# Two-layer attention kernel: row maxima seeded from their unmasked half, transposes of the maxima's parts at a step's end, their copies on ScalarE

## The chip, the core and the metric

The kernel runs on one core of a Trainium2 chip. The metric is the device time of one execution in microseconds, taken as the median of the runs; smaller is better. A core has TensorE (PE in the profile; PEld is its weight load), VectorE (DVE), ScalarE (ACT), GpSimd (POOL) and SyncE (SP), each with its own queue of instructions that it works through in order, and semaphores by which one engine waits for another.

## The reference

Input is `x` of 2 x 1024 x 128. It passes through attention, a feed-forward product with 4-bit weights and a low-rank addition, a second attention and the same feed-forward, each on a layer norm and each added to `x`. Both attentions have 16 heads of 8 channels and are causal (the first has 4 key-value heads, shared by four query heads each). The core of both is the same:

```python
scores = jnp.einsum('bhqd,bhkd->bhqk', q, k) / jnp.sqrt(jnp.float32(HD))
scores = jnp.where(causal[None, None], scores, -jnp.inf)
attn = jax.nn.softmax(scores, axis=-1)
ctx = jnp.einsum('bhqk,bhkd->bhqd', attn, v)
out = ctx.transpose(0, 2, 1, 3).reshape(Bx, Tx, C)
return out @ Wo + bo
```

The softmax takes each query row's maximum away before the exponential. That maximum is what the change is about.

## The kernel before, in words

**Groups and steps.** Heads are worked off in fours. Two layers, two batches and four fours of heads per batch make 16 groups. For one group the kernel goes through 12 steps (`NSTEP`), and each step has four positions j = 0 to 3, one per head (`J`). All engines run the same loop over groups N = -1 to 16 and steps t = 0 to 11, each doing its own part, so the order of the work on an engine is the order in which this loop is written, and engines meet only through semaphores.

**Scores of group N.** In step t, position j, TensorE multiplies a 128-key tile with the queries of one half of the sequence into a bank of PSUM (L1008). ScalarE takes the exponential of it (L650) into `probs`. Steps 0 to 7 are the later half of the queries (half 1, eight key tiles), steps 8 to 11 the earlier (half 0, four key tiles). Width falls from 512 columns to 384, 256 and 128 at steps 5, 6, 7 and again at 9, 10, 11, where the causal edge cuts the tile; in the steps that touch the edge GpSimd zeroes the part above it (L543). Three score banks are in rotation (`S_RING`): a score product waits until the exponential three positions back has read its bank. Two steps later the probabilities are multiplied with the values (`product`, L960, f32, at the end of a step on TensorE) and summed in one bank, which ScalarE copies out when a half is through (`copy_ctx`, L618: half 1 at step 9, half 0 at step 1 of the next group); TensorE transposes that (L939, steps 10 and 3, behind j = 1) and VectorE divides by the sum (L768 to L775).

**Maxima of group N+1, at the same time.** The scores must carry the negative maximum in before they are multiplied, so the maxima of the next group are found during the steps of this one. In step t, position j, TensorE also multiplies a 128-query tile with up to 512 keys (L1016) into one of three other banks (`M_RING`), and VectorE reduces it. `MAX_STEPS` says which tile T, which first key, which width, and whether the causal mask is added: masked pieces go through one custom operation that adds the mask, takes the maximum and is followed by a short read of the accumulator into `top` (L847); plain pieces are a reduction into `top_lo` (L852). Query tiles 4 to 7 have a plain half (keys 0 to 511) and a masked half. A max product waits until the reduction three positions back has read its bank. After step 7 VectorE takes the larger of `top` and `top_lo` for tiles 4 to 7 (L869).

**From the maxima to the queries.** GpSimd splits each maximum into three bf16 parts (`split_max`, L510 to L516: for half 1 at step 8, for half 0 at step 0 of the next group). TensorE transposes the parts into bank 7 (`transpose_parts`, L931) and VectorE copies them out as `top_partsT` (`copy_parts`, L759); both happen in steps 8 and 1 (`PARTS_AT`), the transposes behind j = 1, the copy behind j = 3. SyncE sends them by four small DMAs into three extra rows of the queries (`send_max_rows`, L376). TensorE waits for these rows at step 0 (half 1) and step 8 (half 0) of the group that uses them.

**Side work.** In a few groups the projections, layer norms and feed-forward of other chunks of tokens ride along (`SIDE`). A piece of it is done on TensorE behind j = 1 of its step and uses bank 7 too, so it waits for whoever reads that bank last. At steps 2 and 9, the steps behind those of the parts, there is a piece in groups 4, 5, 8, 9 and 12 (and at step 9 of N = -1). I call the groups without such pieces plain.

Group N = -1 is a start-up in which only maxima and side work are done; group 15 has no maxima of a next group.

Of the kernel before, what the change touches and what calls it, by code (L numbers as in the profile page):

```python
# [7 lines left out]
BF16 = mybir.dt.bfloat16  # L8
# [4 lines left out]
P = 128  # L13
# [52 lines left out]
MAX_STEPS = [(7, CHUNK, 4 * P, True), (4, 0, CHUNK, False), (5, 0, CHUNK, False), (6, 0, CHUNK, False),  # L66
             (7, 0, CHUNK, False), (6, CHUNK, 3 * P, True), (5, CHUNK, 2 * P, True), (4, CHUNK, P, True),
# [79 lines left out]
def hybrid(nc, x, w0, w1, cols, rows, ffn_w, ffn_aT, ffn_b, tables, out):  # L147
    ctx = ExitStack()
    with ctx:
# [88 lines left out]
        max_scores, max_done, top_done, top_step = sem("max_scores"), sem("max_done"), sem("top_done"), sem("top_step")  # L238
# [169 lines left out]
        def _(pool):  # L408
# [93 lines left out]
            def split_max(G, c):  # L502
# [3 lines left out]
                if c == 0:  # L506
                    pool.wait_ge(max_done, PER * (G + 1))
                else:
                    pool.wait_ge(top_done, G + 1)
# [38 lines left out]
        def _(act):  # L548
# [71 lines left out]

            for i in range(PER_BATCH):
                copy_xnT(0, i, HEAD_BANK["ln_T"][i])
# [12 lines left out]
            for N in range(-1, GROUPS + 1):  # L635
                for t in range(NSTEP if N < GROUPS else TAIL_STEPS):
                    u = N * NSTEP + t
                    if not 0 <= N < GROUPS:
                        if t == 1 and N == GROUPS:
                            copy_ctx(N - 1, 0)  # L640
                        for j in range(J):
                            side(u, j)
# [4 lines left out]
                    for j in range(J):  # L647
# [3 lines left out]
                                             ACT.Exp, scale=SCALE).then_inc(exp_done, 1)  # L651
                        if j == J - 1 and t == 1 and N > 0:
# [7 lines left out]
        def _(dve):  # L660
# [92 lines left out]
            def copy_parts(G, c):  # L753

                dve.wait_ge(parts_psum, halves(G, c))
                if G > 0:

                    dve.wait_ge(max_rows[c], G * 16 * J)
                nc.vector.tensor_copy(top_partsT[c][:, :], bank[X_BANK][0:J * PARTS, 0:CHUNK // 2].bitcast(BF16)) \  # L759
                    .then_inc(partsT_done, 1)  # L760

# [72 lines left out]
            for N in range(-1, GROUPS + 1):  # L834
                for t in range(NSTEP if N < GROUPS else TAIL_STEPS):
# [3 lines left out]
                    for j in range(J):  # L839
                        if N + 1 < GROUPS:  # L840
# [4 lines left out]
                            dve.wait_ge(max_scores, m + 1)  # L845
                            if diagonal:
                                nc.vector.tensor_tensor_reduce(  # L847
                                    masked[:, m % M_RING, 0:w], bank[MAX_BANK + m % M_RING][:, 0:w],
                                    causal[:, CHUNK - w:CHUNK], 1.0, LOWEST, ALU.add, ALU.max,
# [5 lines left out]
                        if j == J - 1 and t == PARTS_AT[1] and 0 <= N < GROUPS:  # L855
                            copy_parts(N, 0)
                        if j == J - 1 and t == PARTS_AT[0] and N + 1 < GROUPS:
                            copy_parts(N + 1, 1)
# [6 lines left out]
                    if t == 7 and N + 1 < GROUPS:  # L865

                        k = (N + 1) % BUFS
                        dve.wait_ge(max_done, (N + 1) * PER + (t + 1) * J)
# [216 lines left out]
```

## Time and profile before

| what | value |
|---|---|
| median of 3 runs (621.46 to 623.68) | 622.38 us |
| the profiled execution's own time | 620.93 us |
| its span, first to last instruction | 619.2 us |
| busy: TensorE, VectorE, ScalarE, GpSimd | 531.6, 482.8, 393.0, 240.2 us |
| granted TensorE clock, mean | 0.960 of full speed |
| chain that ended last, by engine | TensorE 58%, VectorE 18%, GpSimd 7%, ScalarE 6%, DMA 4% |

The span leaves out some 1.8 us of the execution that lie around it. TensorE's busy time counts overlapping products, so 86% does not say that it is at its limit; what it waits for inside a step is read from the timeline. The two shares that look high, TensorE and VectorE, are means over steps that have different limits.

### The profile page before, as it was taken

To read this page: it belongs to the slowest core of one execution; us is meant where nothing else is said; L and a number is where in the kernel's file an instruction comes from. 1 tells how busy PE (TensorE), PEld (TensorE's weight loads), DVE (VectorE), ACT (ScalarE), POOL (GpSimd) and SP (SyncE) were. 2 spreads that over 40 slices of the span, in tenths; PEclk is the share of its full clock that TensorE was granted. 3 is DMA by queue.
4 is the path that set the end of the run, shared out by engine and by line. 5 is a ranking of instruction groups with operands and counts; after the bars stand their busy time and mean duration, and the time that the engine had idled before them with its cause. 6 is when DMAs were issued, how large, how long until landed. Compare 5 with 4: busy or idle time off the path is not lost.

```text
span 619.2 us, 11132 instructions
## 1 busy us (share of the span) xinstructions
PE 531.6 (86%) x3610; PEld 219.4 (35%) x3658; DVE 482.8 (78%) x1657; ACT 393.0 (63%) x909; POOL 240.2 (39%) x419
## 2 busy tenths in 40 slices
PE   3346999999999989999699989999699989999975
PEld 2212323333334443443233443443233344333234
DVE  6978889888988878788598888788688988888223
ACT  1301577676767678687476778677566786676851
POOL 6126872222222362795113164587203151313132
PEclk9759799999999999999899999999999999999995
DMA  6252121101010100312220200312320201200001
GB/s 198 102 163 51 40 83 50 49 2 50 3 49 2 50 2 19 83 45 87 67 78 3 78 1 18 100 43 72 100 70 11 75 22 27 68 3 2 2 1 34
DMA packets 17513, 31.04 MB, mean 50 GB/s; under 512 B 2192, under 2 KB 12976, under 8 KB 15472
## 3 DMA queue, kind: packets, MB, share of 16 engines
q1 hardware_dynamic: 16480, 29.07, 15.8%
q10 hardware_dynamic: 976, 1.27, 0.7%
q8 instruction: 29, 0.48, 0.3%
q14 instruction: 28, 0.23, 0.1%
HBM read 19.45 MB, written 7.34 MB: 43 GB/s over the span
## 4 chain that ended last, share of the span: by engine, by line
PE 58%; DVE 18%; POOL 7%; ACT 6%; DMA 4%; issue 4%; SPq 2%; ACTq 0%; POOLq 0%
PE bank L960 17%; PE bank L1008 16%; PE bank L1016 14%; DVE masked L847 6%; ACT probs L650 4%; DVE top_lo L852 3%; PE bank L883 3%; PE bank L939 2%; PE bank L924 2%; PE bank L877 2%; DMA qg<-top_partsT 2%; DVE bn L663 2%; PE bank L931 1%; DMA scratch_q<-qk_parts 1%; DMA kg<-scratch_k 1%
## 5 line engine op out<-in xcount | busy, mean ns | idle before, releaser
L650 ACT ACTIVATE probs<-bank 128x512 f32<-128x512 f32 (+3 forms) x768 | 330.4, 495 | 150.8 <-PE bank L1008 129.0
L847 DVE CUSTOM_DVE_ANT_0 masked<-bank,causal 128x256 bf16<-128x256 f32 (+3 forms) x512 | 226.5, 486 | 81.8 <-PE bank L1016 81.0
L1016 PE MATMUL bank<-kg,qg 125*128 125x512 bf16 (+3 forms) x768 | 245.0, 334 | 36.1 <-DMA kg<-scratch_k 17.7
L1008 PE MATMUL bank<-qg,kg 128*128 128x512 bf16 (+3 forms) x720 | 221.9, 328 | 4.0 <-ACT probs L650 0.9
L543 POOL TENSOR_SCALAR_AFFINE_SELECT probs<-probs 128x512 f32<-128x512 f32 x128 | 81.7, 638 | 263.4 <-ACT probs L650 263.0
L852 DVE TENSOR_REDUCE top_lo<-bank 128x1 f32<-128x512 f32 x256 | 161.9, 681 | 11.4 <-PE bank L1016 10.5
L960 PE MATMUL bank<-probs,vg 128*32 128x512 f32 (+3 forms) x1536 | 163.9, 499 | 0.8 <-issue 0.8
L1008 PEld LDWEIGHTS bank<-qg,kg 128*128 128x128 bf16 x768 | 73.1, 98 | 183.8 <-ACT probs L650 118.4
L1016 PEld LDWEIGHTS bank<-kg,qg 125*128 125x128 bf16 x768 | 75.5, 99 | 74.9 <-issue 21.9
L960 PEld LDWEIGHTS bank<-probs,vg 128*32 128x32 f32 x1536 | 30.4, 108 | 56.0 <-issue 44.4
L847 DVE DVE_READ_ACCUMULATOR2_ANT top<- 128x1 f32 x512 | 41.8, 82 | 0.0
L431 POOL TENSOR_SCALAR rstd<-mean_var 128x4 f32<-128x4 f32 x16 | 3.7, 232 | 68.3 <-DVE mean_var L668 68.3
L301 POOL TENSOR_TENSOR rot<-rot,turn 128x512 f32<-128x512 f32 x24 | 30.1, 1277 | 0.0
L559 ACT COPY xnT<-bank 128x512 f32<-128x512 f32 x16 | 9.4, 590 | 28.5 <-PE bank L877 28.5
L939 PE MATMUL bank<-ident,ctxT 128*128 128x128 f32 x128 | 19.9, 278 | 8.3 <-ACT ctxT L618 4.1
L450 POOL TENSOR_TENSOR x_sb<-x_sb,rows_sb 128x512 f32<-128x512 f32 x16 | 20.2, 1270 | 16.6 <-ACT xn L577 7.5
L931 PE MATMUL bank<-ident,top_parts 128*12 128x128 bf16 x128 | 12.5, 221 | 14.1 <-POOL top_parts L516 14.1
L877 PE MATMUL bank<-ident,xn 128*128 128x128 f32 x64 | 12.4, 327 | 12.4 <-DVE xn L678 10.7
L924 PE MATMUL bank<-xnT,weights 128*128 128x512 f32 x32 | 18.9, 675 | 1.7 <-DVE top_partsT L759 1.2
L585 ACT ACTIVATE rot<-bank,cols_sb 128x512 f32<-128x512 f32 x12 | 8.3, 689 | 18.3 <-PE bank L924 18.3
L939 PEld LDWEIGHTS bank<-ident,ctxT 128*128 128x128 f32 x128 | 14.5, 140 | 15.2 <-issue 6.0
L577 ACT ACTIVATE xn<-x_sb,shift,rstd 128x128 f32<-128x128 f32 x40 | 19.7, 493 | 0.0
(69 smaller groups left out, 359.8 us busy)
## 6 DMA issues: line engine op xcount, KB each, us to landing
qg<-scratch_q SPq DMA_DIRECT2D x48, 192.0 KB
kg<-scratch_k SPq DMA_DIRECT2D x24, 192.0 KB
scratch_k<-qk_parts SPq DMA_DIRECT2D x8, 384.0 KB, 2.6
scratch_q<-qk_parts SPq DMA_DIRECT2D x8, 384.0 KB, 2.6
rot<-rot SPq DMA_DIRECT2D x24, 128.0 KB, 2.3
turn<-in_tables SPq DMA_DIRECT2D x2, 1024.0 KB, 9.8
qg<-top_partsT SPq DMA_DIRECT2D x128, 3.0 KB
x_sb<-in_x SPq DMA_DIRECT2D x4, 256.0 KB, 7.3
```

The source lines that it names most:

```text
L301: ns.tensor_tensor(rot[:, h, s, a, :], rot[:, h, s, a, :], turn[:, l, a, ts], ALU.mult).then_inc(turned[s], 1)
L450: nc.gpsimd.tensor_tensor(tiles(x_sb, i), tiles(x_sb, i), row4(name), ALU.add).then_inc(done, 1)
L543: nc.gpsimd.affine_select(out=p, in_=p, compare_op=ALU.is_ge, fill=0.0, base=0, pattern=[[0, J], [1, P]], channel_multiplier=-1).then_inc( ...
L650: nc.scalar.activation(probs[u % P_RING][:, j, 0:width(t)], bank[score_bank(e)[0]][:, 0:width(t)], ACT.Exp, scale=SCALE).then_inc(exp_done, 1)
L847: nc.vector.tensor_tensor_reduce(masked[:, m % M_RING, 0:w], bank[MAX_BANK + m % M_RING][:, 0:w], causal[:, CHUNK - w:CHUNK], 1.0, LOWEST, ...
L852: nc.vector.tensor_reduce(dst[:, T, j:j + 1], bank[MAX_BANK + m % M_RING][:, 0:w], AX.X, ALU.max).then_inc(max_done, 1)
L877: ins = nc.tensor.transpose(bank[b][:, P * t:P * (t + 1)], src[:, i + t, :], ident[:, :])
L924: nc.tensor.matmul(bank[b][:, :], weight(l, kind), xnT[:, i, :], start=True, stop=True).then_inc(proj[s], 1)
L939: ins = nc.tensor.transpose(bank[X_BANK][:, P * t:P * (t + 1)], ctxT[c][:, P * t:P * (t + 1)], ident[:, :])
L960: ins = nc.tensor.matmul(bank[O_BANK][VW * j:VW * (j + 1), CHUNK - w:CHUNK], vg[G % BUFS][:, kt, jk, :], probs[u % P_RING][:, j, 0:w], sta ...
L1008: nc.tensor.matmul(bank[sbank][:, 0:w], kg[k][:, jk, P * kt:P * (kt + 1)], qg[k][:, j, q0:q0 + w], start=True, stop=True).then_inc(scores, 1)
L1016: nc.tensor.matmul(bank[MAX_BANK + m % M_RING][:, 0:mw], qg[k1][0:MAX_ROW, j, P * T:P * (T + 1)], kg[k1][0:MAX_ROW, jk, key:key + mw], sta ...
```

## The change

Four things are changed. `MAX_STEPS` does the four plain halves first (tiles 7, 6, 5, 4 at steps 0 to 3), then the four masked halves (steps 4 to 7); the widths by step stay as they were. The masked operation of these four takes the plain half's maximum, a column of `top_lo`, as the value it starts from, in place of a constant, and the combination at the end of step 7 goes. The parts are transposed behind j = 3 of steps 8 and 1 and no longer behind j = 1. `copy_parts` moves from VectorE (end of steps 8 and 1) to ScalarE (behind j = 0 of steps 9 and 2). GpSimd's split of half 1 now waits for the last masked maximum itself.

```diff
-MAX_STEPS = [(7, CHUNK, 4 * P, True), (4, 0, CHUNK, False), (5, 0, CHUNK, False), (6, 0, CHUNK, False),
-             (7, 0, CHUNK, False), (6, CHUNK, 3 * P, True), (5, CHUNK, 2 * P, True), (4, CHUNK, P, True),
+MAX_STEPS = [(7, 0, CHUNK, False), (6, 0, CHUNK, False), (5, 0, CHUNK, False), (4, 0, CHUNK, False),
+             (7, CHUNK, 4 * P, True), (6, CHUNK, 3 * P, True), (5, CHUNK, 2 * P, True), (4, CHUNK, P, True),
...
-                    pool.wait_ge(top_done, G + 1)
+                    pool.wait_ge(max_done, PER * G + KT * J)
...
+            def copy_parts(G, c):
+                act.wait_ge(parts_psum, halves(G, c))
+                if G > 0:
+                    act.wait_ge(max_rows[c], G * 16 * J)
+                nc.scalar.copy(top_partsT[c][:, :], bank[X_BANK][0:J * PARTS, 0:CHUNK // 2].bitcast(BF16)) \
+                    .then_inc(partsT_done, 1)
...
+                            if N < 0 and t == PARTS_AT[0] + 1 and j == 0:
+                                copy_parts(N + 1, 1)
                             side(u, j)
...
+                        if j == 0 and t == PARTS_AT[1] + 1:
+                            copy_parts(N, 0)
+                        if j == 0 and t == PARTS_AT[0] + 1 and N + 1 < GROUPS:
+                            copy_parts(N + 1, 1)
...
+                            seed = LOWEST if key == 0 else top_lo[(N + 1) % BUFS][:, T, j:j + 1]
+                            if key != 0:
+                                dve.wait_ge(max_done, m - CT * J + 1)
                             if diagonal:
                                 nc.vector.tensor_tensor_reduce(
                                     masked[:, m % M_RING, 0:w], bank[MAX_BANK + m % M_RING][:, 0:w],
-                                    causal[:, CHUNK - w:CHUNK], 1.0, LOWEST, ALU.add, ALU.max,
+                                    causal[:, CHUNK - w:CHUNK], 1.0, seed, ALU.add, ALU.max,
                                     dst[:, T, j:j + 1]).then_inc(max_done, 1)
...
-                        if j == J - 1 and t == PARTS_AT[1] and 0 <= N < GROUPS:
-                            copy_parts(N, 0)
-                        if j == J - 1 and t == PARTS_AT[0] and N + 1 < GROUPS:
-                            copy_parts(N + 1, 1)
...
-                    if t == 7 and N + 1 < GROUPS:
-                        k = (N + 1) % BUFS
-                        dve.wait_ge(max_done, (N + 1) * PER + (t + 1) * J)
-                        nc.vector.tensor_tensor(top[k][:, CT:KT, :], top[k][:, CT:KT, :], top_lo[k][:, CT:KT, :], ALU.max) \
-                            .then_inc(top_done, 1)
...
+                        if j == J - 1:
+                            for at, G, cc in ((PARTS_AT[1], N, 0), (PARTS_AT[0], N + 1, 1)):
+                                if t == at and 0 <= G < GROUPS:
+                                    pe.wait_ge(*x_left[X_BANK])
+                                    x_left[X_BANK] = transpose_parts(G, cc)
                         if j == 1:
...
-                            for at, G, cc, transpose in ((PARTS_AT[1], N, 0, transpose_parts), (CTX_AT[1], N - 1, 0, transpose_ctx),
-                                                         (PARTS_AT[0], N + 1, 1, transpose_parts), (CTX_AT[0], N, 1, transpose_ctx)):
+                            for at, G, cc in ((CTX_AT[1], N - 1, 0), (CTX_AT[0], N, 1)):
```

How the change moves instructions, first on TensorE in step 8 of group 0: `bank3` to `bank5` hold scores, `bank0` to `bank2` the next group's max products, `bank7` the transposed parts, `bank6` the product with the values. Before:

```order
L1008 MATMUL bank5<-qg0,kg0 128x512
L1016 MATMUL bank2<-kg1,qg1 128x512
L1008 MATMUL bank3<-qg0,kg0 128x512
L1016 MATMUL bank0<-kg1,qg1 128x512
L931 MATMUL bank7<-ident16,top_parts1 12x128 x4
L1008 MATMUL bank4<-qg0,kg0 128x512
L1016 MATMUL bank1<-kg1,qg1 128x512
L1008 MATMUL bank5<-qg0,kg0 128x512
L1016 MATMUL bank2<-kg1,qg1 128x512
L960 MATMUL bank6<-probs2,vg0 32x256 x4
```

And with the change, where line numbers of this part are one lower:

```order
L1007 MATMUL bank5<-qg0,kg0 128x512
L1015 MATMUL bank2<-kg1,qg1 128x512
L1007 MATMUL bank3<-qg0,kg0 128x512
L1015 MATMUL bank0<-kg1,qg1 128x512
L1007 MATMUL bank4<-qg0,kg0 128x512
L1015 MATMUL bank1<-kg1,qg1 128x512
L1007 MATMUL bank5<-qg0,kg0 128x512
L1015 MATMUL bank2<-kg1,qg1 128x512
L930 MATMUL bank7<-ident16,top_parts1 12x128 x4
L959 MATMUL bank6<-probs2,vg0 32x256 x4
```

The four transposes now stand behind all eight products of the step, directly ahead of the product with the values.

On ScalarE the place is step 9 of the same group (`probs1`, width 384) and the copy of the finished half 1 (`ctxT1`). Before:

```order
L650 ACTIVATE probs1<-bank3 128x384
L650 ACTIVATE probs1<-bank4 128x384
L650 ACTIVATE probs1<-bank5 128x384
L650 ACTIVATE probs1<-bank3 128x384
L618 COPY ctxT1<-bank6 128x512
L650 ACTIVATE probs2<-bank4 128x256
```

With the change:

```order
L661 ACTIVATE probs1<-bank3 128x384
L627 COPY top_partsT1<-bank7 12x512
L661 ACTIVATE probs1<-bank4 128x384
L661 ACTIVATE probs1<-bank5 128x384
L661 ACTIVATE probs1<-bank3 128x384
L618 COPY ctxT1<-bank6 128x512
L661 ACTIVATE probs2<-bank4 128x256
```

The copy of the parts stands between the first and the second exponential, so three exponentials and the copy of `ctxT1` are behind it.

## Rows read from the trace of the kernel before

**Rows 1.** The page: the chain that ended last, by engine.

```profile
PE 58%; DVE 18%; POOL 7%; ACT 6%; DMA 4%; issue 4%; SPq 2%; ACTq 0%; POOLq 0%
```

**Rows 2.** Waits: engine line waited for: us in total, times, longest us.

```profile
DVE masked L847 <- PE bank L1016: 81.0, 121, 6.3
...
PE bank L931 <- POOL top_parts L516: 14.1, 16, 3.3
```

**Rows 3.** Timeline, TensorE, step 8 of group 13: start, duration, what, count, [idle before].

```profile
535.26 0.10 PEld L1008 LDWEIGHTS bank<-qg,kg 128*128 128x128 bf16 x1 [0.62 <-issue]
...
536.84 0.38 PE L931 MATMUL bank<-ident,top_parts 128*12 128x128 bf16 x4 [0.54 <-POOL top_parts L516]
537.16 0.39 PE L1008 MATMUL bank<-qg,kg 128*128 128x512 bf16 x1
...
538.70 0.10 PEld L1008 LDWEIGHTS bank<-qg,kg 128*128 128x128 bf16 x1 [0.41 <-ACT probs L650]
```

**Rows 4.** Timeline, TensorE, step 0 of group 14.

```profile
545.11 0.10 PEld L1008 LDWEIGHTS bank<-qg,kg 128*128 128x128 bf16 x1 [0.62 <-issue]
...
546.65 0.38 PE L1016 MATMUL bank<-kg,qg 125*128 125x512 bf16 x1
...
547.53 0.10 PEld L1008 LDWEIGHTS bank<-qg,kg 128*128 128x128 bf16 x1 [0.41 <-ACT probs L650]
```

**Rows 5.** Timeline, GpSimd and VectorE, around the start of step 8 of group 13.

```profile
534.87 0.64 POOL L543 TENSOR_SCALAR_AFFINE_SELECT probs<-probs 128x512 f32<-128x512 f32 x1 [1.11 <-ACT probs L650]
...
536.47 0.23 POOL L516 TENSOR_TENSOR top_parts<-rest,top_parts 128x16 bf16<-128x16 f32 x1
...
534.92 0.62 DVE L869 TENSOR_TENSOR top<-top,top_lo 128x16 f32<-128x16 f32 x1
```

**Rows 6.** Timeline, ScalarE and TensorE, steps 9 and 10 of group 13.

```profile
539.14 1.64 ACT L650 ACTIVATE probs<-bank 128x384 f32<-128x384 f32 x4 [0.47 <-PE bank L1008]
540.73 0.59 ACT L618 COPY ctxT<-bank 128x512 f32<-128x512 f32 x1
541.21 0.67 ACT L650 ACTIVATE probs<-bank 128x256 f32<-128x256 f32 x2
...
541.46 0.63 PE L939 MATMUL bank<-ident,ctxT 128*128 128x128 f32 x4 [0.25 <-ACT ctxT L618]
...
543.45 0.10 PEld L1008 LDWEIGHTS bank<-qg,kg 128*128 128x128 bf16 x1 [0.84 <-ACT probs L650]
```

**Rows 7.** Instruction groups by form, VectorE: busy us, mean ns of one.

```profile
L759 DVE COPY top_partsT<-bank 12x512 bf16<-12x512 bf16 x32 | 12.9, 403 | 2.9 <-PE bank L931 2.9
L732 DVE TENSOR_TENSOR x_sb<-bank,x_sb 128x512 f32<-128x512 f32 x16 | 11.0, 686 | 9.6 <-PE bank L883 9.6
...
L869 DVE TENSOR_TENSOR top<-top,top_lo 128x16 f32<-128x16 f32 x16 | 8.5, 529 | 0.5
...
L785 DVE SCALAR_TENSOR_TENSOR rot<-bank,cols_sb,turn 128x512 f32<-128x512 f32 x4 | 3.0, 746 | 3.0 <-PE bank L924 3.0
```

**Rows 8.** Timeline, VectorE and TensorE, step 5 of group 13.

```profile
530.05 0.08 DVE L847 DVE_READ_ACCUMULATOR2_ANT top<- 128x1 f32 x1
...
530.20 0.33 PE L1016 MATMUL bank<-kg,qg 125*128 125x384 bf16 x1
```

**Rows 9.** Timeline, ScalarE and TensorE, step 2 of group 4.

```profile
198.31 1.09 ACT L650 ACTIVATE probs<-bank 128x512 f32<-128x512 f32 x2
...
198.67 1.16 PE L883 MATMUL bank<-weights,xnT 128*128 128x128 f32 x8
```

**Rows 10.** Timeline, TensorE, step 9 of group 4.

```profile
222.86 0.66 PE L877 MATMUL bank<-ident,xn 128*128 128x128 f32 x4 [0.74 <-DVE top_partsT L759]
```

**Rows 11.** Timeline, TensorE, step 0 of group 7.

```profile
304.23 0.63 PE L1016 MATMUL bank<-kg,qg 125*128 125x512 bf16 x1 [5.19 <-DMA qg<-top_partsT]
```

**Rows 12.** Timeline, TensorE, steps 8 and 9 of the start-up N = -1.

```profile
61.55 0.59 PE L931 MATMUL bank<-ident,top_parts 128*12 128x128 bf16 x4 [3.29 <-POOL top_parts L516]
...
64.40 2.07 PE L924 MATMUL bank<-xnT,weights 128*128 128x512 f32 x2 [0.43 <-DVE top_partsT L759]
```

**Rows 13.** Timeline, ScalarE, group 15.

```profile
580.06 9.01 ACT L650 ACTIVATE probs<-bank 128x512 f32<-128x512 f32 x20
```

More of the change, by code:

```diff
@@ L237, in hybrid @@
         vg_ready = sem("vg_ready")
-        max_scores, max_done, top_done, top_step = sem("max_scores"), sem("max_done"), sem("top_done"), sem("top_step")
+        max_scores, max_done, top_step = sem("max_scores"), sem("max_done"), sem("top_step")
         parts_done, parts_psum, partsT_done = sem("parts_done"), sem("parts_psum"), sem("partsT_done")
@@ L751, in side @@
                     normalise(2 * l + 1, i)
[L753 to L760, printed above, removed]
             def finish_ctx(G, c):
@@ L1020, in _ @@
                                 product(u - PV_LAG)
-                            for at, G, cc, transpose in ((PARTS_AT[1], N, 0, transpose_parts), (CTX_AT[1], N - 1, 0, transpose_ctx),
-                                                         (PARTS_AT[0], N + 1, 1, transpose_parts), (CTX_AT[0], N, 1, transpose_ctx)):
+                            for at, G, cc in ((CTX_AT[1], N - 1, 0), (CTX_AT[0], N, 1)):
                                 if t == at and 0 <= G < GROUPS:
                                     pe.wait_ge(*x_left[X_BANK])
-                                    x_left[X_BANK] = transpose(G, cc)
+                                    x_left[X_BANK] = transpose_ctx(G, cc)
                             if u in SIDE:
```

## The prediction

> **What bounds the kernel now.** I read the chain of waits first: TensorE holds most of it [rows 1], so the question is what TensorE waits for inside a step. Then the table of waits: VectorE's masked maximum waits 81.0 us for max products, so VectorE, for all its busy time, is mostly waiting to be fed; and TensorE's transposes of the parts wait 14.1 us for GpSimd's split, 16 times [rows 2]. Then the timeline of a plain group, step by step. A step of full width works like this: a score product, its exponential, and only then the fourth score product, whose bank that exponential frees; the fourth max product (546.65, 1.54 behind the step's start [rows 4]) waits likewise for the first reduction. So the length of a step is set by latencies round TensorE, and each engine has idle time in it. Step 0 of group 14 has the widths of step 8 but no transposes and takes 547.53 - 545.11 = 2.42 us [rows 4]; step 8 of group 13 takes 538.70 - 535.26 = 3.44 [rows 3]. Of the 1.02 more, the transposes themselves are 537.16 - 536.84 = 0.32 and the rest, 0.70, is the stall for the split.
>
> **The change, part by part.** All terms are made against the profiled execution, 620.93 us (span 619.2 and 1.7 around it), which is 1.45 below the median of the runs.
>
> *a. Transposes behind j = 3 of step 8.* The split ends at 536.70, 1.44 behind the step's start [rows 5]; the last max product starts at 1.54 [rows 4], and the transposes come behind it. The wait goes, the 0.32 stays: 2.42 + 0.32 = 2.74, a gain of 0.70. The split itself does not begin earlier, although the combination of 0.62 us ahead of it goes: GpSimd's causal select runs until 535.51 and stands in front [rows 5]. Eight plain groups (0 to 3, 7, 11, 13, 14): **-5.6**. Groups 6 and 10 are plain too, but behind each of them TensorE waits some 5 us for the max rows, which sit in SyncE's queue behind the loads of another group [rows 11]; what step 8 gains there is waited away, and the same holds for b.
>
> *b. The copy on ScalarE, steps 9 and 10.* In step 9 ScalarE does four exponentials from 539.14, then at 540.73 the copy of the finished half, and TensorE waits 0.25 for it before it transposes it at 541.46 [rows 6]. The copy of the parts goes in behind the first exponential. A copy of 512 elements from PSUM takes ScalarE 0.48 from start to start (540.73 to 541.21 [rows 6]); that this one has 12 partitions and bf16 I take as no saving, since the row is nearest in elements per partition. Bounds are 0.40, the pitch of the 384-wide exponentials in the same rows, and 0.59, the copy's whole duration. About 0.05 of the delay was there already, as the copy waited for the product with the values. So the transposes and the end of step 10 move by 0.43 in the same eight groups: **+3.4**. The rest of ScalarE's delay is covered by its waits (0.47 at 539.14 [rows 6]).
> On the price of that copy the Trainium skill ("ScalarE: Activation LUTs", "What ACT_TABLE_LOAD costs") says that ScalarE takes one element per cycle and lane, bf16 and fp32 alike, 186 ns and 0.833 ns per element, with some 93 ns overlapped: by that estimate 0.52 in place of 0.48, and this term would be +3.8.
>
> *c. The seed.* The order of the widths by step stays; plain and masked 512-wide pieces merely swap steps 0 and 4. But 16 masked operations a group now read a per-partition column. No row shows this operation with one. The nearest: the operation with a per-partition column, a PSUM and an SBUF operand takes 746 ns, the one without the column 686 [rows 7], so 0.06 more. Bounds: 0, if it is fetched while the engine waits, and 0.14, if the 0.08 by which such operations overlap is lost as well to the new wait ahead of each. At steps 5, 6 and 7 it is exposed: the first accumulator read ends at 530.13 and the fourth max product starts at 530.20 [rows 8], with nothing to spare. Step 4 has 0.05 of slack. I take 0.045 x 3 steps x 10 plain groups = **+1.4**.
>
> *d. Step 2 of groups 4, 5, 8, 9, 12.* Side work on TensorE waits there for whoever copies the parts out of bank 7. In group 4 it starts at 198.67. With the change: the first exponential starts at 198.31, the copy 0.49 later and ends at 199.39 [rows 6, 9], some 0.78 later than now. In groups 5 and 9 VectorE is later with its copy, so it is less; 0.70 x 5 = **+3.5** (2.5 to 4.2).
>
> *e. Steps 8 and 9 of the same groups.* The stall at step 8 goes, but the side work at step 9 waits for the copy in any case (0.74 in group 4 now [rows 10]), and ScalarE reaches its copy only behind its own work of step 8. Between -0.6 and +0.1 each; I take -0.25 x 5 = **-1.2**.
>
> *f. The start-up.* TensorE idles 3.29 us until GpSimd's split is through at 61.55, and the projection behind it waits until 64.40 for VectorE's copy, which stands behind two more maxima [rows 12]. Those two now run inside the idle time, and ScalarE, idle, copies at once: 61.55 + 0.59 + 0.59 and two hand-overs make 62.9. **-1.5**, and everything behind it moves. At most -2.4, if the projection of 2.07 us then runs faster; at least 0.
>
> *g. Group 15.* ScalarE does its exponentials there without a gap (20 in 9.01 us [rows 13]), so one copy adds **+0.5**.
>
> *At nothing:* VectorE loses 16 combinations (8.5 us) and 32 copies (12.9 us) [rows 7]; its waits for TensorE cover them. At step 1 the parts are ready long before; the transposes go from the middle of the step to its end (-0.1 to +0.3 a group). SyncE sends the rows 0.7 us later relative to step 9; of half 1 that leaves over 1 us until they are needed, of half 0 several steps.
>
> Sum: -5.6 + 3.4 + 1.4 + 3.5 - 1.2 - 1.5 + 0.5 = **+0.5 us**, that is 621.4 for such an execution and 622.9 for the median. A difference of 0.3% (1.9 us) is about what a measurement of this kernel can tell from none, so my forecast is: no change.
>
> **Rivals.**
> *Faster: what ScalarE and the seed cost is hidden.* If the parts' copy is short enough, or the later copy of the finished half is not what step 10 waits for, b falls towards 0, and if the column is fetched early, c too: 0.5 - 3.4 - 1.4 = -4.3, a median of 618.1. For it speaks ScalarE's idle time in every step; against it that TensorE already waits for that copy [rows 6]. Chance 0.29.
> *Faster: VectorE was the limit after all.* Then the relief counts: 21.4 us removed [rows 7], 256 x 0.06 = 15.4 added, net -6.0, a median of 616.4. Against it stand the 81.0 us for which VectorE waits [rows 2]. Chance 0.08.
> The Trainium skill ("Perfetto Trace Analysis", "Optimizing Scalar/DVE Operations") holds that moving work from VectorE to ScalarE can pay where VectorE is saturated; the row of its waits says that here it is not.
> *Slower: the seed stalls the masked steps.* If each seeded operation starts 0.14 later behind its predecessor or its product, the fourth max product of steps 4 to 7 and so the step is late by about 0.13: 4 x 0.13 x 10 = 5.2, and half of that in the five side groups, 1.3. The sum is then 0.5 - 1.4 + 6.5 = +5.6, a median of 628.0. It decides from about 0.07 a step on. Chance 0.23.
> *Slower: the transposes still wait.* The margin in a is small: the split is through only 0.1 before the last max product starts. If it comes 0.6 later than I think, step 8 keeps some 0.3 of its stall, +2.4 over the eight groups, a median of 625.3; the change would then not do what it says. Chance 0.06.
>
> **How the numbers follow.** Forecast (within 0.3%) 0.34, its own range 620.5 to 624.3; faster 0.29 + 0.08 = 0.37; slower 0.23 + 0.06 = 0.29. The range runs from a little above the cheaper rival's 616.4 to 627.6, just short of the seed rival's full price, and leaves out some 2 in 10.
>
> **What would show it.** Step 8 of a plain group near 2.74 and no wait of the transposes for GpSimd; the copy of the finished half in step 9 some 2.0 us behind the first exponential (1.59 now) and step 9 and 10 together near 5.2 (4.75 now [rows 3, 6]); masked operations with a seed near 0.75 us at 512 wide; steps 5 to 7 longer by some hundredths; side work at step 2 waiting for ScalarE's copy; the first group starting 1.5 us earlier. I am wrong if steps 9 and 10 keep their length (then it is faster), or if steps 4 to 7 grow by a tenth or more (then slower).

## The result: 614.1 us, and the profile after

The changed kernel takes 614.1 us (median of 4 runs, 611.4 to 617.0) against 622.2 for the kernel before on the same chip: ratio 0.989, 95% interval 0.985 to 0.993. Forecast were 622.9 and no change, with a range that began a little above 616.4: **the forecast was wrong**, the kernel is faster. The profiled execution is 614.16 us long (span 612.4), 6.8 less than that of before.

Where it came from shows best in lengths of steps, from the weight load of a step's first score product to that of the next step's, read from the trace (plain groups: median of groups 1, 2, 3, 13, 14; side groups: the sum over 4, 5, 8, 9 and 12):

| step | 0 | 1 | 2 | 3 | 4 | 5 | 6 | 7 | 8 | 9 | 10 | 11 | sum |
|---|---|---|---|---|---|---|---|---|---|---|---|---|---|
| plain, before | 2.42 | 2.63 | 2.89 | 3.28 | 2.85 | 2.43 | 2.14 | 1.66 | 3.44 | 1.89 | 2.86 | 1.66 | 30.15 |
| plain, after | 2.42 | 2.39 | 2.85 | 3.28 | 2.85 | 2.49 | 2.19 | 1.69 | 2.60 | 1.82 | 3.29 | 1.66 | 29.52 |
| 5 side groups, difference | 0 | -0.47 | +2.89 | 0 | 0 | 0 | +0.61 | 0 | -4.78 | +3.08 | 0 | 0 | +1.33 |

The eight plain groups of the forecast lose 4.3 us, groups 6 and 10 0.3, the start-up 3.6 (30.98 to 27.34; it also begins 0.3 earlier), the side groups grow by 1.3, group 15 by 0.4. In a second profile of the changed kernel (experiment 5) the eight plain groups lose 4.4 and the side groups grow by 1.3 again, but groups 6 and 10 lose 1.3, and group 15 does not grow: these two terms vary by themselves.

The chain that ended last, and three rows of the waits:

```profile
PE 60%; ACT 11%; DVE 9%; POOL 7%; issue 5%; DMA 4%; SPq 2%; ACTq 0%; POOLq 0%; DVEq 0%
```

```profile
DVE masked L856 <- PE bank L1015: 48.9, 80, 1.4
DVE top_lo L861 <- PE bank L1015: 40.9, 41, 6.8
...
PE bank L930 <- POOL top_parts L516: 1.4, 4, 0.4
```

Of the wait for GpSimd's split 1.4 us are left of the 14.1 in [rows 2]. VectorE waits for max products as before: 48.9 us ahead of masked maxima and 40.9 ahead of plain ones, 89.8 in all, where it was 81.0 and 10.5. The wait moved to the plain halves, which now come first.

TensorE, step 8 of group 13, which answers to [rows 3] (start, duration, engine and line, what, count):

```profile
529.30 0.39 PE L1007 MATMUL bank<-qg,kg 128*128 128x512 bf16 x1
...
530.62 0.38 PE L1007 MATMUL bank<-qg,kg 128*128 128x512 bf16 x1
530.84 0.38 PE L1015 MATMUL bank<-kg,qg 125*128 125x512 bf16 x1
531.15 0.33 PE L930 MATMUL bank<-ident,top_parts 128*12 128x128 bf16 x3
531.27 0.42 PE L959 MATMUL bank<-probs,vg 128*32 128x256 f32 x3
531.32 0.22 PE L930 MATMUL bank<-ident,top_parts 128*12 128x128 bf16 x1
531.37 0.59 PE L959 MATMUL bank<-probs,vg 128*32 128x256 f32 x5
531.90 0.34 PE L1007 MATMUL bank<-qg,kg 128*128 128x384 bf16 x1
```

The eight products start 0.22 apart with no idle time between them: no wait for another engine sets this step, TensorE's own pace does. The transposes begin 0.31 behind the last of them, and the products with the values begin 0.12 behind the first transpose, before the fourth. The step is 0.18 longer than step 0, which has none, and not 0.32.

ScalarE in step 9, and TensorE at the transposes of step 10 [rows 6]:

```profile
532.33 0.49 ACT L661 ACTIVATE probs<-bank 128x384 f32<-128x384 f32 x1 [0.48 <-PE bank L1007]
532.72 0.56 ACT L627 COPY top_partsT<-bank 12x512 bf16<-12x512 bf16 x1
533.18 1.21 ACT L661 ACTIVATE probs<-bank 128x384 f32<-128x384 f32 x3
534.30 0.56 ACT L618 COPY ctxT<-bank 128x512 f32<-128x512 f32 x1
```

```profile
535.01 0.63 PE L938 MATMUL bank<-ident,ctxT 128*128 128x128 f32 x4 [0.53 <-ACT ctxT L618]
```

The copy of the parts takes 0.46 from start to start (forecast 0.48), the copy of the finished half stands 1.97 behind the first exponential (forecast 2.0), and TensorE waits 0.53 for it where it waited 0.25.

VectorE's 512-wide masked operation with and without the seed: 60 ns apart, as taken from [rows 7]; at 384, 256 and 128 wide the trace has 61, 57 and 59.

```profile
L856 DVE CUSTOM_DVE_ANT_0 masked<-bank,causal,top_lo 128x512 bf16<-128x512 f32 x64 | 44.4, 746 | 1.0 <-PE bank L1015 1.0
...
L856 DVE CUSTOM_DVE_ANT_0 masked<-bank,causal 128x512 bf16<-128x512 f32 x64 | 40.7, 686 | 10.6 <-PE bank L1015 10.6
```

The start-up, which answers to [rows 12]:

```profile
60.48 0.48 PE L930 MATMUL bank<-ident,top_parts 128*12 128x128 bf16 x4 [0.39 <-POOL top_parts L516]
...
60.99 0.57 ACT L627 COPY top_partsT<-bank 12x512 bf16<-12x512 bf16 x1 [2.18 <-PE bank L930]
...
61.62 1.13 PE L923 MATMUL bank<-xnT,weights 128*128 128x512 f32 x2 [0.23 <-ACT top_partsT L627]
```

The projection takes 1.13 where it took 2.07; between 62 and 64 us the granted clock was 1.00 here and 0.50 before.

### The profile page after: what moved, and what is told of

Read it like the earlier page. It is cut to its first block, busy times and chain, and to the rows that moved or that the text cites. A ratio compares the mean times of both kernels' runs of the same rounds, so it can differ in the third digit from the quotient of the medians.

```text
span 612.4 us, 11420 instructions
## 1 busy us (share of the span) xinstructions
PE 532.7 (87%) x3658; PEld 220.1 (36%) x3658; DVE 477.5 (78%) x1609; ACT 402.9 (66%) x941; POOL 238.9 (39%) x419
## 4 chain that ended last, share of the span: by engine, by line
PE 60%; ACT 11%; DVE 9%; POOL 7%; issue 5%; DMA 4%; SPq 2%; ACTq 0%; POOLq 0%; DVEq 0%
PE bank L959 19%; PE bank L1007 17%; PE bank L1015 13%; ACT probs L661 7%; PE bank L882 3%; DVE top_lo L861 3%; PE bank L876 2%; PE bank L938 2%; POOL rot L301 2%; PE bank L923 2%; DMA qg<-top_partsT 2%; ACT top_partsT L627 1%; DMA scratch_q<-qk_parts 1%; ACT ctxT L618 1%; DMA kg<-scratch_k 1%
## 5 line engine op out<-in xcount | busy, mean ns | idle before, releaser
L1007 PE MATMUL bank<-qg,kg 128*128 128x512 bf16 (+3 forms) x768 | 240.9, 332 | 13.7 <-DMA qg<-top_partsT 9.5
L861 DVE TENSOR_REDUCE top_lo<-bank 128x1 f32<-128x512 f32 x256 | 160.4, 682 | 42.0 <-PE bank L1015 40.9
L959 PE MATMUL bank<-probs,vg 128*32 128x512 f32 (+3 forms) x1536 | 165.7, 499 | 1.0 <-issue 1.0
L856 DVE CUSTOM_DVE_ANT_0 masked<-bank,causal,top_lo 128x512 bf16<-128x512 f32 (+3 forms) x256 | 127.4, 546 | 15.2 <-PE bank L1015 14.3
L856 DVE CUSTOM_DVE_ANT_0 masked<-bank,causal 128x512 bf16<-128x512 f32 (+3 forms) x256 | 111.8, 487 | 34.6 <-PE bank L1015 34.6
L959 PEld LDWEIGHTS bank<-probs,vg 128*32 128x32 f32 x1536 | 32.2, 108 | 43.4 <-issue 32.6
L559 ACT COPY xnT<-bank 128x512 f32<-128x512 f32 x16 | 9.4, 590 | 28.5 <-PE bank L876 28.5
L882 PE MATMUL bank<-weights,xnT 128*128 128x128 f32 (+1 forms) x128 | 18.2, 289 | 3.3 <-ACT top_partsT L627 2.1
L774 DVE TENSOR_SCALAR den<-bank 128x16 f32<-128x16 f32 x32 | 5.3, 164 | 19.8 <-PE bank L938 19.8
```

Source lines behind the costliest of these rows:

```text
L856: nc.vector.tensor_tensor_reduce(masked[:, m % M_RING, 0:w], bank[MAX_BANK + m % M_RING][:, 0:w], causal[:, CHUNK - w:CHUNK], 1.0, seed, A ...
L861: nc.vector.tensor_reduce(dst[:, T, j:j + 1], bank[MAX_BANK + m % M_RING][:, 0:w], AX.X, ALU.max).then_inc(max_done, 1)
L882: ins = nc.tensor.matmul(bank[b][:, n * t:n * (t + 1)], xnT[:, i, P * t:P * (t + 1)], w, start=True, stop=True)
L959: ins = nc.tensor.matmul(bank[O_BANK][VW * j:VW * (j + 1), CHUNK - w:CHUNK], vg[G % BUFS][:, kt, jk, :], probs[u % P_RING][:, j, 0:w], sta ...
L1007: nc.tensor.matmul(bank[sbank][:, 0:w], kg[k][:, jk, P * kt:P * (kt + 1)], qg[k][:, j, q0:q0 + w], start=True, stop=True).then_inc(scores, 1)
```

## The experiments

Two theories stood at the start. A: the transposes' place on TensorE brings the gain, and ScalarE's copy and the seed cost what was forecast. B: VectorE's relief, or chance in the start-up, brings it. All ratios are to the kernel before. In the recorded expectations the letters A and B stand for that experiment's own pair of theories.

**1. Transposes of the parts back in mid-step** (copies on ScalarE and seed stay):

```diff
-                        if j == J - 1:
+                        if j == 1:
                             for at, G, cc in ((PARTS_AT[1], N, 0), (PARTS_AT[0], N + 1, 1)):
```

> The changed kernel with the parts' transposes put back behind j = 1, in the main loop and the start-up; their copies stay on ScalarE, the seed stays. Theory A (what the change gains comes from the place of the transposes on TensorE, and at a step's end they hide behind the column products that follow, at 0.18 us and not at the 0.32 of their own length): step 8 of a plain group goes from 2.60 back to about 3.4 us, step 1 from 2.39 to about 2.63, the start-up to about 30 from 27.3; in all +10 to +14, about 626 us, slower than the kernel before since ScalarE's copy is still paid. Theory B (step 1 and the part of step 8 below 2.74 became shorter because VectorE no longer copies the parts at those steps' ends): step 1 stays at 2.39 and step 8 goes only to about 3.3; +6 to +9, about 622.

628.3 us, ratio 1.011 (1.007 to 1.016). Step 1 is 2.63 again and step 8 3.28, the start-up 29.02. Theory A: without the move, the change would have been slower than the kernel before. Step 1 on TensorE, here and in the changed kernel:

```profile
524.47 0.38 PE L1015 MATMUL bank<-kg,qg 125*128 125x512 bf16 x1
524.78 0.39 PE L930 MATMUL bank<-ident,top_parts 128*12 128x128 bf16 x4
525.10 0.39 PE L1007 MATMUL bank<-qg,kg 128*128 128x512 bf16 x1
```

```profile
513.11 0.38 PE L1015 MATMUL bank<-kg,qg 125*128 125x512 bf16 x1
513.42 0.33 PE L930 MATMUL bank<-ident,top_parts 128*12 128x128 bf16 x3
513.54 0.31 PE L959 MATMUL bank<-probs,vg 128*32 128x128 f32 x3
```

In mid-step a max product and the next score product, which would be 0.22 apart, are 0.63 apart: the transposes cost 0.41. At the end the products with the values come 0.43 behind the last max product, where a step without transposes has 0.31.

Step 8 did not go back to 3.44 but to 3.28: the last operation of the split starts 1.05 behind the step's start (541.76, then 542.81) and not 1.21 [rows 3, 5], so the combination had held the split up a little after all: in experiment 3, where it is back, the last operation starts at 1.21 again.

**2. Copies on VectorE**, behind the first reduction of steps 9 and 2, where ScalarE had them behind its first exponential:

```diff
-                act.wait_ge(parts_psum, halves(G, c))
...
-                nc.scalar.copy(top_partsT[c][:, :], bank[X_BANK][0:J * PARTS, 0:CHUNK // 2].bitcast(BF16)) \
...
+                dve.wait_ge(parts_psum, halves(G, c))
...
+                nc.vector.tensor_copy(top_partsT[c][:, :], bank[X_BANK][0:J * PARTS, 0:CHUNK // 2].bitcast(BF16)) \
```

> The changed kernel with the parts' copies on VectorE again, behind the first reduction of steps 9 and 2 (where ScalarE has them behind its first exponential); transposes at the end of the step, seed kept. Theory A (ScalarE's copy pushes back the copy of the finished half, and with it the transposes of step 10): steps 9 and 10 of a plain group 5.10 to 4.75, step 2 of the side groups 4.69 to about 4.0 in groups 4, 8, 12, steps 1 and 8 unchanged at 2.39 and 2.60: about -6, 608 us. Theory B (VectorE with the copy, 0.40 us, holds back the reductions, so the fourth max product of steps 2 and 9 waits): step 9 and step 2 of a plain group grow by 0.2 to 0.4, and the total is 612 to 616.

613.8, ratio 0.990 (0.984 to 0.995). Steps 9 and 10 of a plain group are 4.70 in place of 5.11: ScalarE's copy did cost what the forecast said. But step 2 of the side groups 4, 8 and 12 stays at 4.67, so there it is not the engine. The start-up is 29.10 and begins 1.1 later, which takes back most of the gain. Theory A holds for steps 9 and 10 alone; theory B has the total, but not its reason, as steps 2 and 9 of a plain group do not grow.

**3. No seed**, the combination back at the end of step 7:

```diff
-                                    causal[:, CHUNK - w:CHUNK], 1.0, seed, ALU.add, ALU.max,
+                                    causal[:, CHUNK - w:CHUNK], 1.0, LOWEST, ALU.add, ALU.max,
```

> The changed kernel without the seed: plain halves first, each masked maximum from its constant again and the combination of both halves (0.62 us) at the end of step 7, with GpSimd's split waiting for it. Theory A (the seed costs what steps 5, 6 and 7 grew by, and the split never waited for the combination but for GpSimd's causal select): steps 5 to 7 of a plain group 2.49, 2.19, 1.69 go back to 2.43, 2.14, 1.66, step 8 stays at 2.60, the start-up grows by up to 0.6: -1 to -2, about 612.5 us. Theory B (without the combination the split does start earlier, and that is what took step 8 below 2.74): step 8 grows to 2.8 or more, +2 or more, about 616 us.

614.2, ratio 0.989 (0.984 to 0.994). Steps 5 to 7 are 2.43, 2.14 and 1.66 again, step 8 stays at 2.60: theory A on the lengths. Of the split it was wrong: this now begins 0.34 behind the step's start, as in the kernel before, and 0.17 with the seed. The start-up is 29.54, 2.2 longer and not 0.6, so the total does not move; what the 2.2 are made of stands under f below.

**4. Mid-step transposes in the start-up alone:**

```diff
-                        if j == J - 1:
+                        if j == (1 if N < 0 else J - 1):
```

> The changed kernel with the transposes of the parts behind j = 1 in the start-up alone (the pass ahead of group 0), as before; all else as changed. Theory A (the place there decides: the two last max products and the transposes run without the 3.3 us of idle TensorE ahead, and the projection behind them at the full clock): the gap opens again at about 58.3, the projection behind it is at the low clock (some 2 us in place of 1.1), the start-up goes from 27.3 to 29 to 30: +2 to +3, about 616.5 us. Theory B (the start-up is shorter because GpSimd had its reduction over partitions done 1.1 us earlier in that execution, and because of ScalarE's copy): the start-up stays within 0.5 of 27.3, +0 to +0.5.

615.3, ratio 0.991 (0.988 to 0.994). The start-up is 28.89, 1.55 longer, its step 9 3.28 in place of 1.87. TensorE waits 1.80 ahead of the transposes, and the projection takes 1.91. The granted clock here, then in the changed kernel (columns: stretch, its length, then busy time and count of PE, PEld, DVE, ACT and POOL, PEclk, DMA share, GB/s):

```profile
60.00:62.00 2.00, 0.95 (x7) 0.44 (x7) 0.51 (x3) 0.54 (x2) 1.77 (x5) 0.99 0.58 131
62.00:64.00 2.00, 1.61 (x4) 0.79 (x4) 2.00 (x8) 0.56 (x2) 1.92 (x3) 0.50 0.01 2
```

```profile
58.00:60.00 2.00, 2.00 (x7) 0.39 (x4) 1.83 (x9) 0.69 (x1) 1.82 (x4) 0.50 0.03 7
60.00:62.00 2.00, 1.38 (x8) 0.74 (x8) 1.99 (x9) 1.01 (x2) 1.92 (x4) 0.82 0.57 132
62.00:64.00 2.00, 1.47 (x6) 0.39 (x4) 1.36 (x7) 0.77 (x2) 1.92 (x2) 1.00 0.01 3
```

0.50 is the lower level, 1.2 GHz. Here it comes behind a stretch in which TensorE was busy 0.95 of 2 us, and the projection falls into it. In the changed kernel TensorE was at that level, too, but some 4 us earlier, ahead of the transposes, where it waited for GpSimd in any case. Theory A, but below its price of 2 to 3.

**5. The changed kernel once more**, unedited.

> The changed kernel once more, nothing edited. Theory A (part of the 3.6 us by which the start-up was shorter in the first profile is the place at which GpSimd stood: its additions behind the reduction over partitions began 11.6 us behind the first max product then, 12.4 in the kernel before, and 11.5 to 12.6 in four experiments): the start-up is anywhere from 27.3 to 29.5, in step with that distance, while every plain group is 29.52 again to 0.02. Theory B (the start-up's gain is the change's alone): 27.3 within 0.2 wherever GpSimd stands. The time about 614 either way.

613.6, ratio 0.989 (0.985 to 0.993). A plain group is 29.52 again, but the start-up is 28.54. GpSimd's row there, here and in the first profile:

```profile
50.93 4.95 POOL L450 TENSOR_TENSOR x_sb<-x_sb,rows_sb 128x512 f32<-128x512 f32 x4 [6.68 <-issue]
```

```profile
50.37 4.95 POOL L450 TENSOR_TENSOR x_sb<-x_sb,rows_sb 128x512 f32<-128x512 f32 x4 [6.79 <-issue]
```

The first max product was at 38.11 here and at 38.78 there, so GpSimd stood 12.82 behind it and 11.59: 1.23 later, and the start-up 1.20 longer. In the kernel before the distance was 12.40. From these additions to the split GpSimd has no idle time, and the transposes begin 10.11 behind their start in all three. So some 0.8 of the first profile's 3.6 is where GpSimd stood in that execution, and about 2.8 are left (an estimate from these distances), the projection's 0.94 among them.

**6. VectorE's copies at the end of steps 8 and 1**, ahead of the next reduction:

```diff
+                        if j == J - 1 and t == PARTS_AT[0] and N + 1 < GROUPS:
+                            copy_parts(N + 1, 1)
```

> The changed kernel with the parts' copies on VectorE right behind the last reduction of steps 8 and 1, in the start-up too; transposes at the end of the step, seed kept. Theory A (side work at step 2 waits for the copy wherever that stands behind the first operation of step 2, on either engine, 4.67 to 4.69 us; at the end of step 1 it is half a microsecond earlier): step 2 of the side groups 4.0 to 4.3 us, steps 9 and 10 of a plain group 4.70 to 4.75, in all about -6 against the changed kernel, 608. Theory B (the transposes at the end of step 1 alone set it): step 2 stays at 4.6 or more, total 611.

608.9, ratio 0.980 (0.977 to 0.983). Step 2 of groups 4, 8 and 12 is 4.07, as theory A has it: the copy's place decided, not its engine. Group 4 in the changed kernel, in experiment 2 and here; step 2 starts at 191.06, 192.33 and 191.74:

```profile
192.19 0.56 ACT L627 COPY top_partsT<-bank 12x512 bf16<-12x512 bf16 x1
...
192.80 1.16 PE L882 MATMUL bank<-weights,xnT 128*128 128x128 f32 x8 [0.69 <-ACT top_partsT L627]
```

```profile
194.05 1.16 PE L880 MATMUL bank<-weights,xnT 128*128 128x128 f32 x8 [0.67 <-DVE top_partsT L759]
```

```profile
192.41 0.40 DVE L759 COPY top_partsT<-bank 12x512 bf16<-12x512 bf16 x1
...
192.86 1.16 PE L880 MATMUL bank<-weights,xnT 128*128 128x128 f32 x8
```

A plain group, however, is 29.52 and not shorter: steps 2 and 9 are 3.04 and 2.06 (2.85 and 1.79 in experiment 2), since the copy holds up the first reduction. Steps 9 and 10 make 4.92, not the 4.70 to 4.75 expected.

**7. Transposes behind the products with the values** in steps 8 and 1:

```diff
                     if PV_LAG <= u < GROUPS * NSTEP:
                         product(u - PV_LAG)
+                    for at, G, cc in ((PARTS_AT[1], N, 0), (PARTS_AT[0], N + 1, 1)):
```

> The changed kernel with the transposes of the parts behind the products with the values at the end of steps 8 and 1, in place of ahead of them. Theory A (at 0.18 us they are cheap because the value products, 32 columns wide, start 0.12 behind the first transpose, that is while the transposes run; a full-width score product has to wait 0.32 for them, as in mid-step): behind the value products a full-width score product follows, and steps 8 and 1 of a plain group grow by 0.1 to 0.15, to about 2.72 and 2.51. Theory B (any place at the step's end costs the same, since TensorE waits for nothing there but its own issue): 2.60 and 2.39 again.

615.2 in a single run. Steps 8 and 1 are 2.62 and 2.41, 0.02 longer: theory A, the transposes hidden behind the products that follow, falls. Step 1:

```profile
512.40 0.38 PE L1015 MATMUL bank<-kg,qg 125*128 125x512 bf16 x1
512.71 0.43 PE L959 MATMUL bank<-probs,vg 128*32 128x128 f32 x8
512.95 0.39 PE L930 MATMUL bank<-ident,top_parts 128*12 128x128 bf16 x4
513.27 0.39 PE L1007 MATMUL bank<-qg,kg 128*128 128x512 bf16 x1
```

The gap of 0.31 behind the full-width product is there before narrow products of either kind (12 or 32 columns), and narrow ones follow each other without one. That gave theory C: what costs is the change between full width and narrow, and the step's end has one already. The Trainium skill ("TensorEngine Tiling (Array Packing)", "Key Properties") says that changing the tiling mode drains TensorE. The 0.31 in place of 0.22 fits that, but no run here shows the mode itself.

**8. Eight transposes in place of four, in mid-step:**

```diff
-                for t in range(CT):
+                for t in [*range(CT), *range(CT)]:
                     ins = nc.tensor.transpose(flat[:, P * t:P * (t + 1)],
```

> The transposes of the parts behind j = 1 (as in the first experiment) and each of the four issued twice, so eight in place of four; the second time writes the same values. Theory C (in mid-step the transposes cost two changes between full-width products and narrow ones, about 0.1 us each, and 0.055 for each transpose; at a step's end one change is there anyway): step 1 of a plain group goes from 2.63 to 2.85 us. Theory D (no such fixed part: what they cost, 2.63 - 2.21 = 0.42, goes with their number): step 1 goes to about 3.05.

629.9 in a single run; step 1 is 2.85 and step 8 3.50, 0.22 more each. Theory C: 0.055 a transpose, and of the 0.41 some 0.19 is fixed.

**9. The transposes of the finished halves moved, too**, to the end of steps 3 and 10:

```diff
-                        if j == 1:
+                        if j == J - 1:
                             for at, G, cc in ((CTX_AT[1], N - 1, 0), (CTX_AT[0], N, 1)):
```

> The changed kernel with the transposes of the finished halves, too, moved from behind j = 1 to the end of their steps 3 and 10; all else as changed. Theory C (a change between full-width products and narrow ones costs the same whatever is transposed, and at the step's end ScalarE's copy of the finished half has come without a wait): step 3 of a plain group from 3.28 to about 3.1 us, step 10 from 3.29 to about 2.85, about 606 us. Theory E (VectorE's division of the finished half, which waits for these transposes, then stands ahead of the reductions of steps 4 and 11, and those steps grow by as much): steps 3 + 4 and 10 + 11 together within 0.2 of 6.13 and 4.95, 611 us or more.

612.9, ratio 0.988 (0.983 to 0.993): steps 3 and 10 are 3.28 and 3.25, nothing gained. As theory E said of the sum, but not for its reason: steps 4 and 11 do not grow either. Step 3, then step 10:

```profile
518.29 0.38 PE L1015 MATMUL bank<-kg,qg 125*128 125x512 bf16 x1
518.51 0.60 PE L938 MATMUL bank<-ident,ctxT 128*128 128x128 f32 x4
519.04 1.06 PE L959 MATMUL bank<-probs,vg 128*32 128x512 f32 x8
...
535.15 0.28 PE L1007 MATMUL bank<-qg,kg 128*128 128x256 bf16 x1 [0.35 <-ACT probs L661]
```

These transposes are 128 columns wide and follow the max product 0.22 behind it, with no change of width: there is none to save. So theory C was wrong where it said "whatever is transposed", and stands for narrow products alone. The weight loads show the difference, first of the narrow transposes in step 8 of the changed kernel, then of the wide ones here in step 3:

```profile
531.14 0.20 PEld L930 LDWEIGHTS bank<-ident,top_parts 128*12 128x12 bf16 x4 [0.35 <-issue]
```

```profile
518.29 0.58 PEld L938 LDWEIGHTS bank<-ident,ctxT 128*128 128x128 f32 x4
```

The load of the wide ones begins with the product ahead (both at 518.29), that of the narrow ones 0.30 behind it (531.14, where that product began at 530.84). A wait for a semaphore stands ahead of both kinds in the code, so that is not what makes the gap. In step 10 the wait for ScalarE only moves, to the fourth score product.

**10 to 12. Mixes.** All three have the seed and ScalarE's copy in the start-up alone, none in the main loop. The first has VectorE's copies at the steps' ends and step 1's transposes in mid-step ahead of side work:

> The parts that paid and none of those that cost: in the start-up as the change has it (seed, transposes at the end, ScalarE's copy); in the main loop the transposes at the end of steps 8 and 1, but in mid-step of step 1 where side work follows at step 2; the copies on VectorE at the steps' ends; no seed there, the combination at the end of step 7 as before. Theory A (the costs measured one by one add up): a plain group 29.0 against 29.52, side groups about 37.0 against 38.0, in all -8 to -9 against the changed kernel, about 605.5 us. Theory B (what is saved comes back as waits for the max rows and loads, or as VectorE's copy ahead of the reductions): 610 or more.

609.4, ratio 0.980 (0.978 to 0.983): plain groups 29.38, not 29.0, for the reason found in 6; and TensorE's wait behind group 10 is longer (step 11 there 8.28 against 5.98 in the changed kernel). The second takes up the former:

```diff
+                        at_end = j == J - 1 and u + 1 in SIDE
+                        if at_end or j == 0 and u not in SIDE:
+                            if t == PARTS_AT[1] + (not at_end) and 0 <= N < GROUPS:
+                                copy_parts(N, 0)
```

> The mix of before, with transposes at the end of steps 8 and 1 throughout, and VectorE's copy behind the first reduction of the next step where no side work follows, at the step's end where it does (ScalarE's copy in the start-up alone; seed in the start-up alone). Theory A (the 0.19 us by which step 2 and the 0.25 by which step 9 of a plain group were longer in the mix is the copy ahead of the first reduction, and nothing else was lost there): a plain group about 28.95 us, side groups 37.2, 36.7 and 36.9: about 604. Theory B (the gain comes back as longer waits for rows and loads behind groups 6 and 10 and at the start of 7 and 11): about 608, with those waits longer by 1 us each.

**605.4, ratio 0.975 (0.971 to 0.979)**: plain groups 28.96, groups 4 and 8 37.13, 12 36.58, 5 and 9 36.89, as added up. Behind group 10 some of it comes back as a wait (step 11 7.68 against 5.98), as theory B has it; behind group 6 none (6.14 against 6.98). It beats both kernels. The third moves the transposes of the finished halves besides:

> The mix with VectorE's copies behind the first reduction, and the transposes of the finished halves at the end of steps 3 and 10 as well. If theory C holds for those: step 3 about 3.1, step 10 about 2.6 (its wait for ScalarE was small here already), some 0.4 us a group less than the mix, about 598 us. If theory E holds: within 2 us of the mix, about 604.

605.8, ratio 0.976 (0.970 to 0.981): step 10 is 3.13 against 2.91, so a plain group grows by 0.23 and the side groups shrink by 0.2 each. It is theory E's total.

## Why the forecast was wrong, by its own steps

- **a, too small.** "The wait goes, the 0.32 stays": the wait went, but 0.18 stays, since 2.60 was measured for 2.74. The 0.32 is the time from the first transpose to the next full-width product, a change of width included, and at the step's end that change is paid by the products with the values anyway (experiments 7 to 9).
- **The step that failed outright: step 1 "at nothing".** The same change of place took 2.63 to 2.39 there, with no stall involved, outside the bounds of -0.1 to +0.3; experiment 1 gives it back. The claim behind it, that "the length of a step is set by latencies round TensorE", does not hold for full-width steps: their products follow each other at 0.22 without idle time, and the 1.54 read from [rows 4] as a wait for the first reduction are seven such starts. A place on TensorE is then no matter of what hides it, but of what stands next to it.
- **b, right**: steps 9 and 10 +0.36 in place of +0.43, and experiment 2 gives back 0.41. The copy's price by the Trainium skill ("ScalarE: Activation LUTs", "What ACT_TABLE_LOAD costs") was estimated at 0.52; the trace has 0.46, nearer to the row's 0.48.
- **c, right**: +0.14 a plain group, undone by experiment 3. The rivals in which the seed stalls steps 4 to 7 by 0.13 each, or the transposes still wait for the split (1.4 of 14.1 us left), are out.
- **d, the size right, the cause not.** 0.76 in groups 4, 8 and 12, 0.30 in 5 and 9. It was put down to ScalarE; but VectorE behind its first reduction is as late (experiment 2), and at the step's end it is 0.6 earlier (experiment 6).
- **e, somewhat too small**: steps 8 and 9 of the side groups -1.7 in place of -1.2; steps 1 and 6 there, not costed, make -0.47 and +0.61.
- **f, too small, but not in its own term.** -1.5 was forecast for what is -3.6 in the profiled execution. Some 0.8 of that is GpSimd's place, by chance. From the transposes to the projection it is 1.14 where it was 2.85: these 1.7 are the term itself. The projection takes 0.94 less at the upper level of the clock, which was named as an end and not taken. It ran at the upper level in all seven profiles with the start-up as changed, and at the lower in the kernel before and in experiments 1, 3 and 4. But experiment 3 has the transposes at the step's end, and experiment 8 has them in mid-step and the upper level. Experiment 3, then 8:

```profile
63.26 2.08 PE L925 MATMUL bank<-xnT,weights 128*128 128x512 f32 x2
```

```profile
63.47 1.02 PE L923 MATMUL bank<-xnT,weights 128*128 128x512 f32 x2
```

  So what sets the level stays open, and how much of the 0.94 is the change's. Of experiment 4's 1.55, at the same distance of GpSimd (11.52 and 11.59), 0.78 is the projection and some 0.8 is left for the transposes' place. Experiments 2 and 3 were longer by 1.8 and 2.2, but with GpSimd at 12.48 and 12.56, which makes 0.9 and 1.0 of it. Of the rest 0.9 goes with the copy's place in experiment 2; in experiment 3 0.95 is the projection, and hardly 0.3 is left for the seed. These are estimates.
- **g, not shown**: +0.4 of 0.5 in the first profile, but 0.0 in the rerun (43.90 against 43.89 before). VectorE's relief was rightly put near nothing: with the transposes in mid-step steps 2 and 9 are shorter by 0.04 and 0.07, and that is all.

So by terms, against the sum of +0.5: plain groups (a, b, c and step 1) -4.3 in place of -1.1, start-up -3.9 with its earlier beginning in place of -1.5, side groups +1.3 in place of +2.3, groups 6 and 10 -0.3 in place of +0.3. These are one execution's. The faster outcome came about by neither of the rivals that forecast it.

## What to carry to other kernels

Where TensorE issues without gaps, price an inserted instruction by its neighbours: put narrow products next to narrow ones, and count the changes of width and not only the instructions. Price a copy by what stands behind it in its engine's queue: in a plain group the same copies cost 0.4 us more ahead of VectorE's first reduction, or on ScalarE, than behind that reduction, while side work wanted them early. And look in an unchanged rerun for what moves by itself before a single profile's start-up is explained.

## What the hardware showed that was not expected

- A change from full-width products to narrow ones makes 0.31 us of the 0.22 between starts (experiments 1 and 7); both changes together cost 0.19 around four transposes of 12 columns, which are 0.055 each.
- GpSimd's additions behind its reduction over partitions began 10.4 to 13.5 us behind the first max product in the fourteen profiles. With the start-up as changed it took 27.3 at 11.6, 28.5 at 12.8 and 29.2 at 13.5, and 27.5 at 10.4, where its split waited 1.35 for VectorE and GpSimd no longer held it up. What moves it is not shown.
